# A graph network of four layers on one core: the order of all five engines' queues written anew

## The chip, the core and the metric

One core of one Trainium2 chip. The time is that of the device for one execution, in microseconds (us), as the median of several runs; a profiled execution gives the trace. TensorE (PE) multiplies, VectorE (DVE), ScalarE (ACT) and GpSimd (POOL) work elementwise, SyncE (SP) issues the transfers. Each engine does its own queue in order; a semaphore tells one engine that another is done.

## What is computed

128 graphs with 128 nodes and 128 features, in float32. Four layers of different kind, each on the normalised and rectified `x`, and each added to `x`:

```python
h = jnp.maximum(_layernorm(x, axis=-1), 0.0)
x = x + _L0_gnn_ref(h, adj, nodemask, W, b)        # relu(D (A+1) D (h W + b))
h = jnp.maximum(_layernorm(x, axis=-1), 0.0)
x = x + _L1_gnn_ref(h, adj, gamma, beta, ...)      # softplus(xn W_self + (1 - S A S) xn W_neigh)
h = jnp.maximum(_layernorm(x, axis=-1), 0.0)
x = x + _L2_gnn_ref(h, adj, weight, bias)          # D A D (h W) + b
h = jnp.maximum(_layernorm(x, axis=-1), 0.0)
x = x + _L3_gnn_ref(h, adj, ...)                   # below
```

The last layer is the largest. It has a convolution of one tap and one of 17 taps along the nodes, each with a batch norm; messages `relu(x W_msg + b)` mixed by `exp(-dist)` times the mask, which is `adj`; and a gated unit with the gates `r`, `z` and `n` over both results and `h`.

## The kernel before

Four graphs (`G = 4`) make one group, so there are 32 groups, and a tile of a group is 128 x 512. The whole program is one loop written out: `steps` calls each engine's `body(k, ...)` for k from -4 to 40. In a body each step works on the group `k + a`, where `on[a]` says whether that group exists. So a body holds steps of several groups that follow each other through the layers, at most nine groups apart, and the order of the statements in `body` is the order of the engine's queue. There is no scheduler at run time: what stands first in a queue goes first, and a step that waits holds up all that stands behind it.

Names that the steps below use, in the order in which one group goes through them:

- **Loads.** SyncE loads `x_in` (features), `adj_in` (to sum its rows, `deg`) and `adj_b` (in blocks, which VectorE transposes to `adj_t`).
- **Layer 0.** VectorE's `st0` and `mv0` (mean and variance), `pin0`; GpSimd raises to the power -0.5 (`rs0`, `rsd`); VectorE's `r0d`, `nm0`; ScalarE's `xh0`; TensorE transposes it to `bank_a`, ScalarE's `h0t`, TensorE's product with `w0`, VectorE's `y0`, TensorE's product with `adj_t` (`a0`), `t0`, `u0`, `x1`.
- **Layer 1.** `st1`, `mv1`, `nm1`, `cc` on ScalarE, `stc`, `mvc`, `pin1`, GpSimd's `q1`, `nmq`, ScalarE's `z1`; TensorE transposes it to `bank_a`, ScalarE's `z1t`; TensorE's products with `w1n` (then VectorE's `y1`) and `w1ns` (then ScalarE's `self1`), the product with `adj_t` (`a1`), `pre`, then `sp_a`, `sp_l`, `sp`, `x2`.
- **Layer 2.** `st2`, `mv2`, `pin2`, `rs2`, `r2d`, `nm2`, ScalarE's `h2`, TensorE's product with `adj_t` (`a2`), ScalarE's `z2t`, the product with `w2_sb` into `bank_c`, VectorE's `x3`.
- **Layer 3.** `st3`, `mv3`, `pin3`, GpSimd's `rs3`, VectorE's `nm3`, ScalarE's `xh3`; TensorE transposes it to `bank_a`; ScalarE's `ht_hi` and `ht`, VectorE's `ht_lo`. Products of this layer are split: three matmuls with high and low parts. The first convolution (`c1`, `c1_hi`, `c1_lo`), the taps `taps_p`, `taps_q`, `taps_r` of the second (9, 8 and 9 of them, three matmuls each), the distances (`mp`, `dl`, `dr`, `dlt`, `drt`, one matmul of 512 columns), `m3`, the product of `msg` and `m3` (`a3`), `xn_hi`, `xn_lo`, `he`, `ho`, `cv`, `xc_hi`, `xc_lo`, and the gates in `GR`, `GZ`, `GI`, `GH`; `ge`, `rz`, `rn`, `vn`, `ne`, `nq`, `hd`, `zd`, `ot`.
- **Result.** The last layer works on features by nodes. VectorE turns `ot` in blocks of 32 (`xt`), SyncE swaps the blocks of `x3` by 16 transfers (`swap_blocks`, into `x3b`), GpSimd adds them to `x4`, SyncE writes it in four transfers.

Constants are made in the first bodies: ScalarE rounds all split weights (`w_hi`), VectorE takes the difference in two halves (`low_weights`, tile `w_lo`).

`bank_a` takes in turn the transposes of `xh0`, of `z1`, of `xh3`, and the products with `w0` and `w1n`, so each of them also waits for the reader of the one before.

Of the kernel before, what the change touches and what calls it, by code (L numbers as in the profile page):

```python
# [1067 lines left out]
```

## Time and profile before

| | us |
|---|---|
| median of 3 runs | 953.22 |
| lowest and highest run | 952.87 to 953.71 |
| profiled execution | 952.01 |
| its span, first to last instruction | 950.2 |
| TensorE busy | 876.9 |
| ScalarE busy | 840.1 |
| VectorE busy | 832.7 |
| GpSimd busy | 376.2 |
| chain that ended last, share of TensorE | 58% |

The span is what the trace covers; the execution takes a little longer than its span. The busy time of TensorE is counted to the modelled end of each matmul, and matmuls overlap, so the distance from start to start tells more than the duration. A row such as `bank_a<-ident,xh x4` is four matmuls of one group, written to the tile ahead of the arrow. Buffer numbers are left out in the profile: `x` can be `x1`, `x2` or `x3`, `xh` is `xh0` or `xh3`, `nm` is `nm0` to `nm3`, `rs` likewise. An idle time stands in brackets behind a row with what ended it.

### The profile page before, as it was taken

What the parts mean: (1) busy time and instruction counts of PE and PEld (TensorE: products, weight loads), DVE (VectorE), ACT (ScalarE), POOL (GpSimd) and SP (SyncE); (2) the same over time, 40 slices, a digit from 0 to 9 for tenths busy, and PEclk for the clock granted to TensorE, in tenths of its full rate; (3) what the DMA queues carried; (4) which work ended last, traced back from release to release, by engine and by line L of the source; (5) the groups of instructions that cost most, each with busy time, mean ns of one, the idle gap of its engine ahead of it and who ended that gap; (6) DMA issues with size and microseconds to landing.
All of it is one profiled execution on the core that took longest, in us unless ns stands there. A gap on an engine that the chain in (4) does not pass through costs nothing.

```text
span 950.2 us, 19936 instructions
## 1 busy us (share of the span) xinstructions
PE 876.9 (92%) x6240; PEld 810.4 (85%) x6240; DVE 832.7 (88%) x3186; ACT 840.1 (88%) x1922; POOL 376.2 (40%) x335
## 2 busy tenths in 40 slices
PE   2348999999999999999999999999999999999984
PEld 1348999999999999999999999999999989999873
DVE  4577899999999999999999999999999999988654
ACT  2548999999999999999999999999999999999753
POOL 4144333444443434444433434444334344433211
PEclk9959999999999999999999999999999999999998
DMA  7111222123322221333222113332221133221203
GB/s 178 33 34 34 42 43 44 30 47 57 57 55 53 53 43 27 55 57 56 54 52 55 36 32 56 57 57 53 54 53 36 33 56 58 48 33 15 30 12 44
DMA packets 245386, 45.64 MB, mean 48 GB/s; under 512 B 210848, under 2 KB 245024, under 8 KB 245152
## 3 DMA queue, kind: packets, MB, share of 16 engines
q1 hardware_dynamic: 245280, 44.37, 25.2%
q8 instruction: 49, 0.80, 0.4%
q14 instruction: 57, 0.47, 0.2%
HBM read 27.54 MB, written 8.39 MB: 38 GB/s over the span
## 4 chain that ended last, share of the span: by engine, by line
PE 58%; DVE 24%; ACT 7%; POOL 5%; issue 4%; SPq 1%; DMA 0%; POOLq 0%; DVEq 0%; ACTq 0%
PE bank_c L899 7%; PE bank_conv L906 6%; PE bank_conv L907 6%; PE bank_conv L908 6%; DVE st L646 5%; ACT xh L456 4%; PE bank_a L893 4%; POOL rs L439 4%; PE bank_a L899 4%; PE bank_hn L899 3%; PE bank_rb L941 3%; DVE x L705 3%; DVE stc L646 2%; DVE mv L652 2%; PE bank_rb L906 2%
## 5 line engine op out<-in xcount | busy, mean ns | idle before, releaser
L407 POOL TENSOR_TENSOR x2b<-x,b_bc 128x512 f32<-128x512 f32 x32 | 41.0, 1283 | 320.5 <-DVE x L809 320.5
L906 PE MATMUL bank_conv<-c_hi,w_hi 128*128 128x264 f32 (+1 forms) x544 | 161.8, 297 | 1.7 <-DVE c_lo L790 1.7
L907 PE MATMUL bank_conv<-c_lo,w_hi 128*128 128x264 f32 (+1 forms) x544 | 156.7, 288 | 0.0
L908 PE MATMUL bank_conv<-c_hi,w_lo 128*128 128x264 f32 (+1 forms) x544 | 156.4, 288 | 0.0
L906 PEld LDWEIGHTS bank_conv<-c_hi,w_hi 128*128 128x128 f32 x544 | 102.7, 189 | 7.5 <-DVE c_lo L790 2.1
L907 PEld LDWEIGHTS bank_conv<-c_lo,w_hi 128*128 128x128 f32 x544 | 103.0, 189 | 2.9
L908 PEld LDWEIGHTS bank_conv<-c_hi,w_lo 128*128 128x128 f32 x544 | 102.8, 189 | 0.0
L906 PE MATMUL bank_conv<-cs_hi,w_hi 128*128 128x256 f32 x288 | 84.7, 294 | 0.0
L646 DVE BATCH_NORM_STATS2 st<-x 128x6 f32<-128x128 f32 x384 | 83.0, 280 | 0.2
L907 PE MATMUL bank_conv<-cs_lo,w_hi 128*128 128x256 f32 x288 | 82.5, 286 | 0.0
L908 PE MATMUL bank_conv<-cs_hi,w_lo 128*128 128x256 f32 x288 | 82.2, 285 | 0.0
L899 PE MATMUL bank_c<-y,adj_t 128*128 128x128 f32 x512 | 69.5, 280 | 4.1 <-DVE y L796 4.1
L439 POOL TENSOR_TENSOR rs<-pin,neg_half 128x4 f32<-128x4 f32 x32 | 45.9, 1435 | 60.6 <-DVE pin L717 60.6
L899 PEld LDWEIGHTS bank_c<-y,adj_t 128*128 128x128 f32 x512 | 64.3, 196 | 4.8 <-DVE y L796 4.8
L456 ACT ACTIVATE xh<-x,nm,rs 128x128 f32<-128x128 f32 x128 | 52.8, 483 | 14.7 <-DVE nm L728 14.7
L422 POOL TENSOR_TENSOR q<-pin,neg_half 128x4 f32<-128x4 f32 x32 | 32.5, 1017 | 82.5 <-DVE pin L666 82.5
L893 PE MATMUL bank_a<-ident,xh 128*128 128x128 f32 x256 | 40.2, 281 | 24.6 <-ACT xh L456 24.4
L893 PEld LDWEIGHTS bank_a<-ident,xh 128*128 128x128 f32 x256 | 29.1, 143 | 36.6 <-DVE y L734 20.0
L456 ACT ACTIVATE h<-x,nm,r2d 128x128 f32<-128x128 f32 x128 | 52.8, 483 | 5.6 <-DVE nm L867 5.4
L652 DVE BATCH_NORM_AGGREGATE mv<-st 128x2 f32<-128x6 f32 x512 | 49.0, 158 | 8.7 <-issue 0.6
L427 POOL TENSOR_TENSOR rsd<-pind,neg_half 128x8 f32<-128x8 f32 x32 | 52.4, 1636 | 9.8 <-DVE dm L674 8.3
L907 PEld LDWEIGHTS bank_conv<-cs_lo,w_hi 128*128 128x128 f32 x288 | 54.5, 189 | 1.4
(210 smaller groups left out, 3107.4 us busy)
## 6 DMA issues: line engine op xcount, KB each, us to landing
adj_in<-in_adj SPq DMA_DIRECT2D x32, 256.0 KB, 3.6
x_in<-in_x SPq DMA_DIRECT2D x32, 256.0 KB, 3.0
adj_b<-in_adj SPq DMA_DIRECT2D x128, 64.0 KB, 3.1
x3b<-x SPq DMA_DIRECT2D x512, 16.0 KB, 1.9
out<-x SPq DMA_DIRECT2D x128, 64.0 KB, 2.6
w_raw<-in_conv_t SPq DMA_DIRECT2D x1, 1088.0 KB, 5.5
w_raw<-in_ih_t SPq DMA_DIRECT2D x1, 384.0 KB, 5.5
w_raw<-in_hh_t SPq DMA_DIRECT2D x1, 192.0 KB, 5.2
```

The costliest lines, as they stand in the source:

```text
L407: nc.gpsimd.tensor_tensor(x2b[:], x2[:], b2_bc[:].unsqueeze(1).broadcast_to([P, G, P]), ALU.add).then_inc(S["x2b_done"], 1)
L422: nc.gpsimd.tensor_tensor(q1[:], pin1[:], neg_half[:, 0:G], ALU.pow).then_inc(S["q1_done"], 1)
L427: nc.gpsimd.tensor_tensor(rsd[:], pind[:], neg_half[:], ALU.pow).then_inc(S["rsd_done"], 1)
L439: nc.gpsimd.tensor_tensor(rs3[:], pin3[:], neg_half[:, 0:G], ALU.pow).then_inc(S["rs3_done"], 1)
L456: last = nc.scalar.activation(dst[:, g], src[:, g], func, bias=shift[:, g:g + 1], scale=scale[:, g:g + 1])
L646: last = nc.vector.bn_stats(st[:, g], src[:, g])
L652: last = nc.vector.bn_aggr(mv[:, g], st[:, g])
L893: last = nc.tensor.transpose(dst[:, g], src[:, g], ident[:])
L899: last = nc.tensor.matmul(dst[:, g], lhs(g), rhs(g), start=True, stop=True)
L906: nc.tensor.matmul(dst, w_hi[:, w], hi, start=start, stop=False)
L907: nc.tensor.matmul(dst, w_hi[:, w], lo, start=False, stop=False)
L908: return nc.tensor.matmul(dst, w_lo[:, w], hi, start=False, stop=stop)
```

## The change

The queues of TensorE, ScalarE, VectorE, GpSimd and SyncE are put in another order. No instruction is added or taken away, no tile gets another size, and no product is formed in another way. Where the new order lets a step overtake a reader that was safely ahead before, there is a new wait: `ht` and `rz` on ScalarE wait for `hd` and `zd` of an earlier group, `msg` is waited for ahead of `a3`, and `dlt` ahead of `a2`. A wait of `s_in` for `y1` goes. The start of a body is another one too, so that `on[3]` can be `on[2]` for the same step; this alone changes nothing in a queue.

The core of the diff (SyncE, GpSimd, and one place each of ScalarE, VectorE and TensorE):

```diff
 SyncE
-                if on[-3]:
-                    sp.wait_ge(S["x3_done"], k - 3)
-                    wait(sp, S["x4_done"], k - 7)
+                if on[-2]:
+                    sp.wait_ge(S["x3_done"], k - 2)
+                    wait(sp, S["x4_done"], k - 6)
...
 GpSimd
+                if on[4]:
+                    pool.wait_ge(S["pind_done"], 2 * (k + 4))
+                    wait(pool, S["dm_done"], k + 3)
+                    wait(pool, S["bb_done"], k + 3)
+                    nc.gpsimd.tensor_tensor(rsd[:], pind[:], neg_half[:], ALU.pow).then_inc(S["rsd_done"], 1)
...
 ScalarE
+                if on[-1]:
+                    act.wait_ge(S["nl_done"], k - 1)
+                    nc.scalar.activation(nq[:], ne[:], ACT.Exp, bias=ln2[:], scale=-1.0).then_inc(S["nq_done"], 1)
+                if on[1]:
+                    act.wait_ge(S["ht_psum"], k + 1)
+                    nc.scalar.activation(ht_hi[:, p], XA[:], ACT.Relu).then_inc(S["ht_hi_done"], 1)
+                    act.wait_ge(S["ht_psum"], k + 1)
+                    wait(act, S["hd_done"], k - 1)
+                    nc.scalar.activation(ht[:, p], XA[:], ACT.Relu).then_inc(S["ht_done"], 1)
...
 TensorE
+                if on[3]:
+                    wait(pe, S["dlt_done"], k + 2)
+                    pe.wait_ge(S["h2_done"], k + 3)
+                    per_graph(GR, lambda g: h2[:, g], lambda g: adj_t[:, (s + 2) % 4, g]).then_inc(S["a2_done"], 1)
...
+                if on[4]:
+                    pe.wait_ge(S["z1_done"], k + 4)
+                    transposes(XA, z1).then_inc(S["z1t_psum"], 1)
```

GpSimd's order in one body was `x2b`, `rs2`, `crs`, `he`, `q1`, `rsd`, `x4`, `ho`, `rs3`, `rs0`; now it is `rsd`, `rs0`, `x2b`, `rs2`, `crs`, `ho`, `he`, `x4`, `q1`, `rs3`. SyncE's was: swaps of `x3`, `x_in`, `out`, `adj_in`, `adj_b`; now it is swaps, `adj_b`, `out`, `x_in`, `adj_in`, and the swaps are those of a group one later.

TensorE, in the middle of the program, from the product with `w2_sb` to the transposes of `xh3`, in the order before. The rows left out are taps and the rest of each group of four:

```order
L899 MATMUL bank_c<-w2_sb,z2t 128x128 [waits z2t_done]
...
L893 MATMUL bank_a<-ident,z1 128x128 [waits z1_done]
...
L980 MATMUL bank_rb<-drt,dlt 128x512 [waits drt_done,dlt_done]
...
L899 MATMUL bank_a<-w1n,z1t 128x128 [waits z1t_done]
...
L899 MATMUL bank_in<-m3,msg 128x128 [waits m3_done]
...
L906 MATMUL bank_rb<-ht_hi,w_hi 128x512 [waits ht_lo_done]
...
L893 MATMUL bank_a<-ident,xh3 128x128 [waits xh3_done,y1_done]
```


And in the new order, from the transposition of `dr` on:

```order
L1022 MATMUL bank_rb<-ident,dr 128x128 [waits r_lo_done]
L908 MATMUL bank_conv<-c1_hi,w_hi 128x256 [waits peb_done,pea_done]
...
L901 MATMUL bank_c<-w2_sb,z2t 128x128 [waits z2t_done]
...
L1032 MATMUL bank_rb<-drt,dlt 128x512 [waits drt_done,dlt_done]
...
L895 MATMUL bank_a<-ident,z1 128x128 [waits z1_done]
...
L908 MATMUL bank_conv<-cs_hi,w_hi 128x256
...
L901 MATMUL bank_a<-w1n,z1t 128x128 [waits z1t_done]
...
L908 MATMUL bank_conv<-cs_hi,w_hi 128x256
...
L901 MATMUL bank_in<-m3,msg 128x128 [waits msg_done,m3_done]
...
L895 MATMUL bank_a<-ident,xh3 128x128 [waits xh3_done,y1_done]
```


The distance matmul has moved ahead of five `taps_q` and five `taps_r`, the transposes of `z1` stand later, three taps ahead of `w1n`, and the product of the gate `r` with `ht` no longer stands ahead of the transposes of `xh3`. `a2`, `w2` and the gates' products with `ht` and `xc` have moved too.

ScalarE around `xh3`, before:

```order
L563 ACTIVATE ne<-ne 128x512 [waits ne_done]
L566 ACTIVATE msg<-mp 128x512 [waits mp_done]
L569 ACTIVATE nq<-ne,ln2 128x512 [waits nl_done]
L572 ACTIVATE bank_rb<-bank_rb 128x512 [waits dist_done]
L577 ACTIVATE z1t<-bank_a,vec 128x512 [waits z1t_psum]
L456 ACTIVATE xh0<-x_in,nm0,r0d 128x128 [waits x_loaded_1,nm0_done]
...
L456 ACTIVATE xh3<-x3,nm3,rs3 128x128 [waits nm3_done]
...
L587 ACTIVATE xn_hi<-bank_in 128x512 [waits a3_done]
L590 ACTIVATE ht_hi<-bank_a 128x512 [waits ht_psum]
L592 ACTIVATE ht<-bank_a 128x512 [waits ht_psum]
```


And now, from `xh0` on:

```order
L454 ACTIVATE xh0<-x_in,nm0,r0d 128x128 [waits x_loaded_1,nm0_done]
...
L575 ACTIVATE ne<-vn,gb 128x512 [waits vn_done]
L454 ACTIVATE z1<-cc,nmq,q1 128x128 [waits nmq_done]
...
L581 ACTIVATE bank_rb<-bank_rb 128x512 [waits dist_done]
L583 ACTIVATE msg<-mp 128x512 [waits mp_done]
L588 ACTIVATE z1t<-bank_a,vec 128x512 [waits z1t_psum]
L591 ACTIVATE ne<-ne 128x512 [waits ne_done]
L454 ACTIVATE xh3<-x3,nm3,rs3 128x128 [waits nm3_done]
...
L462 ACTIVATE nq<-ne,ln2 128x512 [waits nl_done]
L465 ACTIVATE ht_hi<-bank_a 128x512 [waits ht_psum]
L468 ACTIVATE ht<-bank_a 128x512 [waits hd_done,ht_psum]
```


`xh0` has left the place between `z1t` and `xh3` and stands ahead of `z1`; `nq` has moved from ahead of `z1t` to behind `xh3`; `ht` has a wait for `hd`. `h2` has moved ahead of `dlt` and the two `pe_sb` (not in these rows).

VectorE from `x3` to `nm3`, before:

```order
L705 SCALAR_TENSOR_TENSOR x3<-bank_c,crs,x2b 128x128 [waits x3b_loaded_1,w2_done]
...
L710 TENSOR_SCALAR pin0<-mv0 128x4 [waits mv0_done]
L646 BN_STATS st3<-x3 128x6 [waits x3_done]
...
L652 BN_AGGR mv3<-st3 128x2 [waits st3_done]
...
L717 TENSOR_SCALAR pin3<-mv3 128x4 [waits mv3_done]
L720 SCALAR_TENSOR_TENSOR hd<-nq,ht 128x512 [waits nq_done]
L723 TENSOR_TENSOR m3<-bank_rb,adj_t 128x512 [waits ex_done]
L728 SCALAR_TENSOR_TENSOR nm3<-mv3,rs3 128x4 [waits rs3_done]
L731 TENSOR_REDUCE deg<-adj_in 128x4 [waits adj_loaded_1]
L734 TENSOR_TENSOR y1<-bank_a,s_in 128x512 [waits w1n_done]
L738 SCALAR_TENSOR_TENSOR zd<-hd,rz 128x512 [waits hd_done,rz_done]
```


And now:

```order
L786 SCALAR_TENSOR_TENSOR x3<-bank_c,crs,x2b 128x128 [waits x3b_loaded_1,w2_done]
...
L791 TENSOR_SCALAR pind<-deg 128x4 [waits deg_done]
L794 SCALAR_TENSOR_TENSOR nmq<-mvc,q1 128x4 [waits q1_done]
L645 BN_STATS st3<-x3 128x6 [waits x3_done]
...
L645 BN_STATS st0<-x_in 128x6 [waits x_loaded_0]
...
L651 BN_AGGR mv3<-st3 128x2 [waits st3_done]
...
L806 TENSOR_SCALAR deg0<-deg0 128x4 [waits pind_done]
L809 TENSOR_SCALAR pin3<-mv3 128x4 [waits mv3_done]
L812 TENSOR_REDUCE deg<-adj_in 128x4 [waits adj_loaded_1]
L815 TENSOR_REDUCE cin<-adj_t 128x4 [waits adj_t_done]
L820 SCALAR_TENSOR_TENSOR nm3<-mv3,rs3 128x4 [waits rs3_done]
L823 TENSOR_TENSOR m3<-bank_rb,adj_t 128x512 [waits ex_done]
```


`st0` has come between `st3` and its aggregate `mv3`, `pin0` and `hd` have left, and `deg` and the sum `cin` now stand ahead of `nm3`. `hd` now stands behind `y1`.

## Rows read from the trace of the kernel before

**Rows 1.** The page's head: the span and the busy time of each engine.

```profile
span 950.2 us, 19936 instructions
...
PE 876.9 (92%) x6240; PEld 810.4 (85%) x6240; DVE 832.7 (88%) x3186; ACT 840.1 (88%) x1922; POOL 376.2 (40%) x335
```

**Rows 2.** Windows, one body: length; PE, PEld, DVE, ACT, POOL busy (instructions); clock; DMA share, GB/s.

```profile
450.91:478.08 27.17, 26.90 (x197) 24.98 (x196) 25.69 (x100) 25.98 (x61) 11.58 (x10) 1.00 0.27 50
```

**Rows 3.** Waits in 205 to 749 us, 20 bodies: total us, times, longest.

```profile
PEld bank_a L893 <- DVE y L734: 12.3, 18, 0.8
...
PEld bank_c L899 <- ACT z2t L557: 3.8, 20, 0.2
```

**Rows 4.** Timeline of TensorE: start, us, instruction and count, idle time before.

```profile
450.91 0.60 PE L893 MATMUL bank_a<-ident,xh 128*128 128x128 f32 x4
...
469.68 0.60 PE L893 MATMUL bank_a<-ident,z 128*128 128x128 f32 x4
...
472.93 1.05 PE L899 MATMUL bank_a<-w1n,z1t 128*128 128x128 f32 x8
...
474.95 0.39 PE L907 MATMUL bank_rb<-ht_lo,w_hi 128*128 128x512 f32 x1
...
475.83 0.63 PE L893 MATMUL bank_a<-ident,xh 128*128 128x128 f32 x4 [0.27 <-ACT xh L456]
```

**Rows 5.** Timeline of ScalarE in the same body.

```profile
451.54 0.60 ACT L467 ACTIVATE h0t<-bank_a 128x512 f32<-128x512 f32 x1
...
469.33 0.62 ACT L563 ACTIVATE ne<-ne 128x512 f32<-128x512 f32 x1
...
470.38 0.71 ACT L569 ACTIVATE nq<-ne,ln 128x512 f32<-128x512 f32 x1
...
471.51 0.76 ACT L577 ACTIVATE z1t<-bank_a,vec 128x512 f32<-128x512 f32 x1
472.17 1.64 ACT L456 ACTIVATE xh<-x_in,nm,r0d 128x128 f32<-128x128 f32 x4
474.04 1.65 ACT L456 ACTIVATE xh<-x,nm,rs 128x128 f32<-128x128 f32 x4 [0.23 <-DVE nm L728]
```

**Rows 6.** Timeline of VectorE in the same body.

```profile
463.27 0.57 DVE L862 TENSOR_SCALAR pind<-deg 128x4 f32<-128x4 f32 x1
...
469.22 1.12 DVE L705 SCALAR_TENSOR_TENSOR x<-bank_c,crs,x2b 128x128 f32<-128x128 f32 x4
470.25 0.58 DVE L710 TENSOR_SCALAR pin<-mv 128x4 f32<-128x4 f32 x1
...
472.25 0.69 DVE L720 SCALAR_TENSOR_TENSOR hd<-nq,ht 128x512 f32<-128x512 f32 x1
...
473.84 0.16 DVE L728 SCALAR_TENSOR_TENSOR nm<-mv,rs 128x4 f32<-128x4 f32 x1 [0.31 <-POOL rs L439]
```

**Rows 7.** Timeline of GpSimd in the same body.

```profile
463.07 0.75 POOL L419 TENSOR_TENSOR he<-ht,pe_sb 128x256 f32<-128x256 f32 x1
...
468.82 1.29 POOL L433 TENSOR_TENSOR x<-xt,x3b 128x512 f32<-128x512 f32 x1
...
472.42 1.39 POOL L439 TENSOR_TENSOR rs<-pin,neg_half 128x4 f32<-128x4 f32 x1 [1.61 <-DVE pin L717]
```

**Rows 8.** TensorE's first matmul of the first convolution for groups 2, 29 and 32.

```profile
97.84 0.47 PE L906 MATMUL bank_conv<-ht_hi,w_hi 128*128 128x512 f32 x1
...
832.25 0.48 PE L906 MATMUL bank_conv<-ht_hi,w_hi 128*128 128x512 f32 x1
...
910.67 0.50 PE L906 MATMUL bank_conv<-ht_hi,w_hi 128*128 128x512 f32 x1 [1.90 <-DVE ht_lo L758]
```

**Rows 9.** Timeline of ScalarE near the end.

```profile
896.19 0.28 ACT L543 ACTIVATE dlt<-bank_rb 128x128 fp32r<-128x128 f32 x1 [1.18 <-PE bank_rb L953]
896.37 1.64 ACT L456 ACTIVATE h<-x,nm,r2d 128x128 f32<-128x128 f32 x4
```

**Rows 10.** Timeline of SyncE's queue: the block swaps of one group.

```profile
465.95 11.20 SPq L330 DMA_DIRECT2D x3b<-x  x16
```

More of the change, by code:

```diff
@@ new lines, in body @@
+                if on[1]:
+                    dve.wait_ge(S["c_done"], k + 1)
+                    bn(cc, stc, S["stc_done"])
+                if on[3]:
+                    wait(dve, S["sin_done"], k + 2)
+                    dve.wait_ge(S["deg_done"], k + 3)
+                    nc.vector.tensor_scalar(deg0[:], deg[:], 0.0, None, ALU.is_equal).then_inc(S["deg0_done"], 1)
+                if on[1]:
+                    dve.wait_ge(S["stc_done"], k + 1)
+                    aggregate(stc, mvc, S["mvc_done"])
@@ L664, in body @@
+                if on[3]:
+                    dve.wait_ge(S["deg0_done"], k + 3)
+                    nc.vector.tensor_tensor(pind[:, 4:8], deg[:], deg0[:], ALU.add).then_inc(S["pind_done"], 1)
                 if on[1]:
@@ L935, in body @@
                 if on[1]:
-                    if k < 2:
-                        pe.wait_ge(S["loads_weights"], N_WEIGHTS * 16)
-                    pe.wait_ge(S["ht_done"], k + 1)
-                    wait(pe, S["ge_done"], k)
-                    for g in range(G):
-                        last = nc.tensor.matmul(MSG_S[:, g // 2, g % 2], ht[:, p, g], w_msg_se, start=True, stop=True)
-                    last.then_inc(S["msg_psum"], 1)
-                    taps_p(1, 9).then_inc(S["convp_done"], 1)
@@ L969, in body @@
[L969 to L981 removed]
+                    taps_r(5, 8)
@@ L1031, in body @@
                     per_graph(XC, lambda g: adj_t[:, (s + 3) % 4, g], lambda g: y0[:, g]).then_inc(S["a0_done"], 1)
+                if on[2]:
+                    if k < 2:
+                        pe.wait_ge(S["loads_weights"], N_WEIGHTS * 16)
+                    pe.wait_ge(S["ht_done"], k + 2)
+                    wait(pe, S["ge_done"], k + 1)
+                    for g in range(G):
+                        last = nc.tensor.matmul(MSG_S[:, g // 2, g % 2], ht[:, q, g], w_msg_se, start=True, stop=True)
+                    last.then_inc(S["msg_psum"], 1)
@@ new lines, in body @@
+                if on[3]:
+                    pe.wait_ge(S["z2t_done"], k + 3)
+                    per_graph(XC, lambda g: z2t[:, g], lambda g: w2_sb[:]).then_inc(S["w2_done"], 1)
+                if on[2]:
+                    pe.wait_ge(S["dlt_done"], k + 2)
+                    pe.wait_ge(S["drt_done"], k + 2)
+                    nc.tensor.matmul(flat(XB), dlt[:], flat(drt), start=True, stop=True).then_inc(S["dist_done"], 1)
+                    taps_q(3, 8)
+                    pe.wait_ge(S["cs_lo_done"], k + 2)
+                    pe.wait_ge(S["pea_done"], k + 2)
+                    pe.wait_ge(S["peb_done"], k + 2)
+                    taps_r(0, 5)
```

566 lines of the change are left out of this document (266 added, 300 removed).

## The prediction

> **What bounds the kernel now.** I read the page's busy times first. TensorE is busy 876.9 of 950.2 us [rows 1]; ScalarE and VectorE are busy too, so the second view is the windows over one body of the loop. From one first matmul of the `xh0` transposes to the next it is 27.17 us, with TensorE at 26.90, ScalarE at 25.98 and VectorE at 25.69, and the granted clock at 1.00, which is 2.4 GHz [rows 2]. All three are nearly full, so a wait on any one can reach another, but TensorE is the fullest. Third, the waits of the middle of the run: in 20 bodies TensorE's weight loads for the transposes wait 12.3 us, put down to VectorE's `y` but ended at the last by ScalarE's `xh` [rows 3, 4], and those of `z2t` 3.8 us [rows 3]. The last two matmuls of 512 columns ahead of the transposes of `xh3` begin at 474.95 and 0.23 later, and each holds its place for 0.23, so TensorE is ready at 474.95 + 0.46 = 475.41; the transposes start at 475.83 [rows 4]. That is 0.42 to 0.43 us in a body; `z2t` costs 3.8 / 20 = 0.19 of weight load, of which I count 0.14 on the path, as part of a weight load always lies beside the matmul before it. The 0.43 is made so: ScalarE does `z1t`, then `xh0` (four pieces, 1.64), then waits 0.23 for `nm3`, then `xh3`, 474.04 + 1.65 = 475.69 [rows 5]. `nm3` waited 0.31 for GpSimd's `rs3` [rows 6, 7]. So a body is 27.17 = 26.60 of TensorE's work + 0.57 of waits. That 26.60 is the floor for any order; nothing in the change alters an instruction.
>
> **The change, part by part.** It adds and removes no work; each queue keeps its instructions. What matters is whether the new order has waits of its own. I laid the new body out, with starts to starts as in the trace: 0.37 us for a tap (three matmuls; 469.68 to 472.93 is four transposes 0.45, the distance matmul 0.24 and seven taps, so 2.56 / 7), 0.89 for a product per graph, 0.70 for three matmuls of 512, 0.45 for four transposes [rows 4].
>
> *First place: z1 to xh3.* TensorE now transposes `z1` at the body's end, then runs three taps, the product with `w1n`, one tap and `msg` by `m3`, and then transposes `xh3`. From the start of `z1`'s transposes this is 0.45 + 1.11 + 0.89 + 0.37 + 0.89 = 3.71 us; `w1n` is reached after 1.56. On ScalarE `xh0` has left the gap: `z1t`, the logarithm of `ne`, `xh3`. ScalarE can begin 0.63 after the transposes do, as `h0t` at 451.54 after 450.91 [rows 4, 5]; `z1t` ends 0.76 later, and with the hand-over that is 1.39 to 1.5 against 1.56: slack about 0.1. The logarithm starts at 0.63 + 0.66 = 1.29 and leaves the engine 0.53 later (its busy time is 0.62, of which 0.09 overlaps the next), so `xh3` starts at 1.82, and it ends at 3.47; with the 0.14 that passed between 475.69 and 475.83 it is 3.61 against 3.71 [rows 4, 5]. Slack 0.1 again. The 0.43 goes, and the next late thing is this same chain, by a hair.
>
> *Second place: x3 to nm3.* `xh3` may start 1.82 after `z1`'s transposes only if `nm3` is there. In the trace `x3` starts at 469.22 and `nm3` ends at 474.00: 4.78 us [rows 6]. Now `st0` (0.78) stands between `st3` and its aggregate, but `pin0`, which took 0.58 there, is gone: about 5.0. TensorE's work from the end of `w2`'s product to the `z1` transposes is 0.24 + ten taps, 3.94, so `xh3` may start at 5.76; `x3` starts 0.2 to 0.4 after the product. 5.0 + 0.4 = 5.4: slack 0.4. `z2t` is now cast 0.2 after its product, before `drt`, while TensorE does one transpose and three taps (1.22): a cast of this size takes 0.60, as `h0t`, so it needs 0.2 + 0.60 + 0.05 = 0.85. That wait goes too; `drt` follows `z2t` and ends about 0.2 before the distance matmul.
>
> *Third place: nq, hd, ht.* `nq` moves behind `xh3`, `hd` behind it on VectorE, and ScalarE's `ht` now waits for `hd`. Behind `ht` on ScalarE stand `self1`, `xn_hi`, `h0t` and `xc_hi`, and TensorE's transposes of `xh0` wait for `ht`. Times after `z1`'s transposes: `nq` 3.38 to 4.09, `hd` 4.12 to 4.81 (0.69), `ht` 4.84 to 5.43 [rows 5, 6]; TensorE reaches the `xh0` transposes at 3.71 + 0.45 + 0.89 + 0.89 = 5.94. Slack 0.4. Cost nothing, covered by the `w1ns` and `a1` products; without that cover up to 0.4 of it would show.
>
> *Queues.* On SyncE the sixteen block swaps of `x3b`, 11.20 us [rows 10], move ahead of `adj_b` and `out`. `x_in` is asked for when `x1` is done and read by `st0` some 8 us later; the swaps are by far the most of the queue's work, with about 5 us more for the eight other blocks and the two whole loads, 16 of 26.6, so it reaches `x_in` with 9 us to spare. Nothing. On GpSimd `ho`, `he` and `x4` now run one after another, about 2.8 us.
>
> *The port.* A `TENSOR_SCALAR` of four elements took 0.57 us on VectorE where `nm3`, as small, takes 0.16; it started at 463.27 and ended at 463.84, and GpSimd's `he` ran 463.07 to 463.82 [rows 6, 7]. The reverse shows in `rs3`: it starts while `hd` runs and takes 1.39. In the new order `deg0` falls beside `x4` (1.29). I put its delay at 0 to 1.3; I take 0.4, from where I place the two, and it lies before `x3`, which waits for TensorE by then, so it costs nothing. The Trainium skill, "SBUF — State Buffer", section "Who interferes with whom", says VectorE and GpSimd take turns on a shared port pair, whole instructions at a time, and that such a VectorE operation waits for the GpSimd one to end. By it the delay could be all of `x4`, and the sum would be that of the port rival below; by the rows alone it is the 0.4. The trace agrees with the rule at 463.84.
>
> *Fill.* TensorE's order in the first bodies is the same. VectorE reaches `y0` of group 1 about 1.1 us sooner (the transposition of group 2's `adj_t` no longer stands ahead), and `h2` of group 1 comes before `cc` of group 2. But the `w_lo` work stays ahead of `nm3`, and `nmq` of group 2 now stands behind the first half of it. I come to `xh3` of group 1 0.7 us sooner (`nm3` then follows the second half of `w_lo` at once, and no longer waits for `rs3`), and `c1` of group 1 lies a little later behind `sp_a`: -0.8 in all up to the second first convolution, between -2 and +2.
>
> *Middle.* From the second to the 29th first convolution it is 832.25 - 97.84 = 734.4 us for 27 bodies, 27.20 each [rows 8]. The new body I put at 26.60 + 0.07 (two slacks of 0.1 are not always kept), and leave 1 us in all for the irregular bodies that the mean holds now: 27 x 26.67 + 1 = 721.1. Minus 13.3.
>
> *Drain.* From the 29th to the 32nd first convolution it is 910.67 - 832.25 = 78.4. There ScalarE's `h2` of group 32 stands behind `dlt`, which waits 1.18 for TensorE [rows 9]; in the new order `h2` is ahead of `dlt`, and TensorE's product with it comes before the seven taps. I count 26.6 + 26.2 + 22.7 = 75.5, and give back 0.5: minus 2.4. The tail after it is a chain in both, and stays.
>
> Sum: 950.2 - 0.8 - 13.3 - 2.4 = 933.7 of span. The profiled execution took 952.01, 1.81 more than its span, and the median of the runs is 953.22, 1.21 above it: 933.7 + 1.81 + 1.21 = 936.7. I say 936.5.
>
> **The rivals.** *Half of it* (24 in 100): the slacks of 0.1 are not kept, and the body waits 0.3 at `w1n` and `xh3`. For: ScalarE and VectorE are 95% full. Against: both slacks are on one chain whose pieces all have rows. 27 x 0.23 = 6.2 more: 943. *A new wait by the port* (5 in 100), on the slow side: `deg0` waits for all of `x4`, then `mvc`, `pin1`, `q1`, `nmq` and `z1` come late, and TensorE waits at the transposes of `z1`. Its slack is some 0.3; 1.29 - 0.3 = 1.0 a body would be 27.6, 27 x 0.4 = +11 against today, less 3 for the ends: 961. It is slower than before once the wait passes 0.57 + 3.2 / 27 = 0.69 a body. Against: `x3` between them waits for TensorE anyway. *The order does nothing* (4 in 100): the 0.57 comes back in other waits of the same size, and only the ends gain or lose: 950 to 955. *More than forecast* (7 in 100): fill and drain each give 2 more: 932.
>
> **How the numbers follow.** The forecast has 60 in 100: 933.5 to 940. The range takes in the half case and most of the better one: 931 to 945. A difference under about 0.2% can't be told from none here. Faster 0.92, same 0.03, slower 0.05.
>
> **What would show it.** A body of 26.6 to 26.75 in the windows; no wait of TensorE for `xh` above 0.1 a body; `ne` by the logarithm directly ahead of `xh3`; `hd` ended before `ht` could start. Wrong if the body stays at 27.1 with another name on the wait, most likely `z1` or `xh`, or if the gain sits in the ends and not in the middle.

## The result, and the profile after

| | before | after |
|---|---|---|
| median, us | 953.47 (4 runs, 952.87 to 953.93) | 929.88 (4 runs, 929.24 to 930.27) |
| span of the profiled execution, us | 950.2 | 927.5 |

The ratio is 0.9752, with an interval of 0.9735 to 0.9769. The forecast was 936.5 within 931 to 945: direction and place were right, but the time lies 1.1 us below the range.

The page's head and its chain of work, after. TensorE's share of the chain was 58% before.

```profile
span 927.5 us, 20061 instructions
...
PE 862.8 (93%) x6240; PEld 812.8 (88%) x6240; DVE 814.3 (88%) x3186; ACT 834.8 (90%) x1922; POOL 393.2 (42%) x335
...
PE 89%; DVE 3%; ACT 3%; issue 1%; POOL 0%; POOLq 0%; DVEq 0%; ACTq 0%
```

The window of one body, from one first convolution to the next, with the columns of [rows 2]:

```profile
442.53:469.02 26.49, 26.49 (x196) 25.12 (x195) 25.03 (x100) 25.78 (x62) 12.21 (x10) 1.00 0.29 54
```

TensorE is busy for all of it, and the body is 26.49 where it was 27.17. The waits of 205 to 749 us, where [rows 3] had two of TensorE's weight loads, now hold no row of TensorE at all. The longest ones are GpSimd's; below these, the two longest of VectorE and ScalarE:

```profile
DVE y L830 <- PE bank_a L901: 11.7, 20, 0.6
DVE x L786 <- PE bank_c L901: 5.9, 19, 0.3
ACT ht_hi L465 <- PE bank_a L895: 5.4, 20, 0.3
...
ACT dlt L549 <- PE bank_rb L1010: 5.2, 21, 0.2
```

The two engines wait for TensorE, and TensorE for nobody. The first matmuls of the first convolution, which answer to [rows 8], cut the time into stretches:

```profile
98.31 0.39 PE L908 MATMUL bank_conv<-ht_hi,w_hi 128*128 128x512 f32 x1
...
813.20 0.39 PE L908 MATMUL bank_conv<-ht_hi,w_hi 128*128 128x512 f32 x1
...
888.88 0.50 PE L908 MATMUL bank_conv<-ht_hi,w_hi 128*128 128x512 f32 x1 [1.21 <-DVE ht_lo L854]
```

| stretch | before | after | difference | forecast |
|---|---|---|---|---|
| start to group 2 | 97.84 | 98.31 | +0.5 | -0.8 |
| group 2 to 29, 27 bodies | 734.41 | 714.89 | -19.5 | -13.3 |
| group 29 to 32 | 78.42 | 75.68 | -2.7 | -2.4 |
| from there to the end of the span | 39.53 | 38.62 | -0.9 | 0 |

So the miss is the middle: 714.89 / 27 = 26.48 a body where 26.67 and 1 us in all were forecast.

TensorE from z2t to xh3, which answers to [rows 4]:

```profile
457.00 0.28 PE L910 MATMUL bank_conv<-c_hi,w_lo 128*128 128x256 f32 x1
457.11 1.05 PE L901 MATMUL bank_c<-w_sb,z2t 128*128 128x128 f32 x8
457.92 0.48 PE L1032 MATMUL bank_rb<-drt,dlt 128*128 128x512 f32 x1
...
461.94 0.60 PE L895 MATMUL bank_a<-ident,z 128*128 128x128 f32 x4
...
463.49 1.07 PE L901 MATMUL bank_a<-w1n,z1t 128*128 128x128 f32 x8
...
464.76 1.05 PE L901 MATMUL bank_in<-m,msg 128*128 128x128 f32 x8
...
465.66 0.60 PE L895 MATMUL bank_a<-ident,xh 128*128 128x128 f32 x4
466.09 1.06 PE L901 MATMUL bank_hn<-w1ns,z1t 128*128 128x128 f32 x8
```

And ScalarE in the same body, which answers to [rows 5]:

```profile
462.57 0.78 ACT L588 ACTIVATE z1t<-bank_a,vec 128x512 f32<-128x512 f32 x1
463.25 0.62 ACT L591 ACTIVATE ne<-ne 128x512 f32<-128x512 f32 x1
463.77 1.64 ACT L454 ACTIVATE xh<-x,nm,rs 128x128 f32<-128x128 f32 x4
465.31 0.71 ACT L462 ACTIVATE nq<-ne,ln 128x512 f32<-128x512 f32 x1
...
466.84 0.60 ACT L468 ACTIVATE ht<-bank_a 128x512 f32<-128x512 f32 x1
```

`xh3` ends at 463.77 + 1.64 = 465.41, 0.25 before TensorE takes it up, and `z1t` at 463.35, 0.14 before the product with `w1n` at 463.49. VectorE and GpSimd, which answer to [rows 6, 7]:

```profile
456.98 0.35 DVE L765 TENSOR_SCALAR deg<-deg 128x4 f32<-128x4 f32 x1
...
462.64 0.16 DVE L820 SCALAR_TENSOR_TENSOR nm<-mv,rs 128x4 f32<-128x4 f32 x1
...
466.05 0.69 DVE L840 SCALAR_TENSOR_TENSOR hd<-nq,ht 128x512 f32<-128x512 f32 x1
```

```profile
456.03 1.28 POOL L434 TENSOR_TENSOR x<-xt,x3b 128x512 f32<-128x512 f32 x1
...
461.59 1.01 POOL L440 TENSOR_TENSOR rs<-pin,neg_half 128x4 f32<-128x4 f32 x1 [2.69 <-DVE pin L809]
```

`nm3` ends at 462.80, nearly 1 us before `xh3` starts, and `rs3` takes 1.01 where it took 1.39 beside `hd` [rows 7]. `hd` ends at 466.74, and `ht` starts at 466.84 behind `ht_hi` (466.29 + 0.60): the added wait costs nothing.

### The profile page after: what moved, and what is told of

Same layout as the page of the kernel before. It is cut to its first block, busy times and chain, and to the rows that moved or that the text cites. A ratio compares the mean times of both kernels' runs of the same rounds, so it can differ in the third digit from the quotient of the medians.

```text
span 927.5 us, 20061 instructions
## 1 busy us (share of the span) xinstructions
PE 862.8 (93%) x6240; PEld 812.8 (88%) x6240; DVE 814.3 (88%) x3186; ACT 834.8 (90%) x1922; POOL 393.2 (42%) x335
## 3 DMA queue, kind: packets, MB, share of 16 engines
HBM read 27.54 MB, written 8.39 MB: 39 GB/s over the span
## 4 chain that ended last, share of the span: by engine, by line
PE 89%; DVE 3%; ACT 3%; issue 1%; POOL 0%; POOLq 0%; DVEq 0%; ACTq 0%
PE bank_conv L909 12%; PE bank_conv L908 11%; PE bank_conv L910 11%; PE bank_c L901 9%; PE bank_a L901 6%; PE bank_a L895 4%; PE bank_hn L901 3%; PE bank_rb L997 3%; PE bank_rb L901 3%; PE bank_in L901 3%; PE bank_z L908 2%; PE bank_z L910 2%; PE bank_rb L908 2%; PE bank_rb L910 2%; PE bank_z L909 2%; PE bank_rb L909 2%
## 5 line engine op out<-in xcount | busy, mean ns | idle before, releaser
L908 PE MATMUL bank_conv<-c_hi,w_hi 128*128 128x264 f32 (+1 forms) x544 | 158.7, 292 | 2.2 <-DVE c_lo L886 2.2
L409 POOL TENSOR_TENSOR rs<-pin,neg_half 128x4 f32<-128x4 f32 x32 | 45.0, 1406 | 156.1 <-DVE pin L668 156.1
L908 PE MATMUL bank_conv<-cs_hi,w_hi 128*128 128x256 f32 x288 | 87.5, 304 | 0.0
L423 POOL TENSOR_TENSOR crs<-cin,neg_half 128x8 f32<-128x8 f32 x32 | 67.8, 2119 | 21.5 <-DVE cin L717 21.5
L440 POOL TENSOR_TENSOR rs<-pin,neg_half 128x4 f32<-128x4 f32 x32 | 32.3, 1008 | 87.9 <-DVE pin L809 87.9
L454 ACT ACTIVATE z<-cc,nmq,q 128x128 f32<-128x128 f32 x128 | 52.3, 478 | 6.0 <-DVE nmq L794 6.0
L908 PEld LDWEIGHTS bank_conv<-cs_hi,w_hi 128*128 128x128 f32 x288 | 54.7, 190 | 0.0
L910 PEld LDWEIGHTS bank_conv<-cs_hi,w_lo 128*128 128x128 f32 x288 | 54.6, 190 | 0.0
```

Of the source, the lines that this page charges most:

```text
L409: nc.gpsimd.tensor_tensor(rs0[:], pin0[:], neg_half[:, 0:G], ALU.pow).then_inc(S["rs0_done"], 1)
L423: nc.gpsimd.tensor_tensor(crs[:, p], cin[:], neg_half[:, 0:8], ALU.pow).then_inc(S["crs_done"], 1)
L440: nc.gpsimd.tensor_tensor(rs3[:], pin3[:], neg_half[:, 0:G], ALU.pow).then_inc(S["rs3_done"], 1)
L454: last = nc.scalar.activation(dst[:, g], src[:, g], func, bias=shift[:, g:g + 1], scale=scale[:, g:g + 1])
L908: nc.tensor.matmul(dst, w_hi[:, w], hi, start=start, stop=False)
L910: return nc.tensor.matmul(dst, w_lo[:, w], hi, start=False, stop=stop)
```

## The experiments

Two questions stood: is it the place of `xh0` and `z2t` on ScalarE that took the waits away, and how much room is left; and where did the further 6 us come from. Bodies are the distances between first convolutions in the middle of each run. The kernels with `xh0` back, with `z2t` behind `drt` and with TensorE's new order alone ran once, so they have no interval.

**xh0 back between z1t and the logarithm,** in the changed kernel.

```diff
 ScalarE
-                if on[4]:
-                    act.wait_ge(S["nm0_done"], k + 4)
-                    act.wait_ge(x_loaded[q], (u + p + 2) * 16)
-                    scaled(xh0, x_in[:, q], r0d, nm0, S["xh0_done"])
...
                     nc.scalar.activation(z1t[:], ...
+                if on[4]:
+                    act.wait_ge(S["nm0_done"], k + 4)
+                    act.wait_ge(x_loaded[q], (u + p + 2) * 16)
+                    scaled(xh0, x_in[:, q], r0d, nm0, S["xh0_done"])
```

> The changed order with one step undone: ScalarE's xh0 stands again between z1t and the logarithm of ne, 1.56 us of issue. Theory A (TensorE's body of 26.47 has no wait because the chain z1 transposes, z1t, logarithm, xh3, xh3 transposes just fits, with 0.1 us to spare): each body gets 1.56 - 0.1 = 1.45 us longer, about 27.9, and the whole some 28 x 1.45 = 40 us, about 970. Rival B (the gain came from elsewhere, and ScalarE, which has some 0.7 us of idle time in a body, takes up part of it): a body of at most 27.3, the whole at most 955.

Measured: 970.66, body 27.95. TensorE at the transposes of `xh3`, by its timeline:

```profile
458.47 0.63 PE L895 MATMUL bank_a<-ident,xh 128*128 128x128 f32 x4 [1.28 <-ACT xh L454]
458.94 1.06 PE L901 MATMUL bank_hn<-w1ns,z1t 128*128 128x128 f32 x8
```

The first theory is right. This one step, put back, costs 1.47 a body, more than the 0.70 that the whole change won: here the logarithm of `ne` stands between `xh0` and `xh3` too, which it did not in the kernel before, so this is not the price of the old place in the old order.

**z2t behind drt,** in the changed kernel.

```diff
 ScalarE
-                if on[2]:
-                    act.wait_ge(S["a2_done"], k + 2)
-                    nc.scalar.activation(z2t[:], GR, ACT.Copy).then_inc(S["z2t_done"], 1)
...
+                if on[2]:
+                    act.wait_ge(S["a2_done"], k + 2)
+                    nc.scalar.activation(z2t[:], GR, ACT.Copy).then_inc(S["z2t_done"], 1)
```

> The changed order with z2t cast after drt again, as before the change. drt would start when its transposition is there, 1.0 to 1.1 us later z2t. Theory A: TensorE reaches the product with z2t 1.2 us after the transposition of dr and then waits 0.8 us in each body, with another 0.1 for the start after a gap; body about 27.4, whole 953 to 957. Rival B: z2t has slack and the order of the two is worth at most the 0.2 us that the trace of before showed as a wait: body 26.7 at most, whole 936 at most.

Measured: 960.35, body 27.45, so 0.97 more. The body is that of the first theory, but the time lies above its 953 to 957: of the 31.1 that the span is longer than after, the 27 bodies give 26.3, the stretch ahead of them 1.8 and the three behind them 2.9. TensorE's timeline, and its weight loads' after it:

```profile
471.51 0.28 PE L910 MATMUL bank_conv<-c_hi,w_lo 128*128 128x256 f32 x1
472.50 1.16 PE L901 MATMUL bank_c<-w_sb,z2t 128*128 128x128 f32 x8 [0.71 <-ACT z2t L568]
473.42 0.47 PE L1032 MATMUL bank_rb<-drt,dlt 128*128 128x512 f32 x1
```

```profile
472.50 0.97 PEld L901 LDWEIGHTS bank_c<-w_sb,z2t 128*128 128x128 f32 x8 [0.92 <-ACT z2t L568]
```

The idle time in brackets is 0.71, and the body lost 0.97. From start to start, the tap ahead of `w2` holds 0.99 here and 457.11 - 457.00 = 0.11 after, so 0.88 more; then the product itself holds 0.92 here and 0.81 after, so 0.11 more. 0.88 + 0.11 = 0.99, which is the 0.97 within the rounding of the rows. The same timeline of the changed kernel, weight loads:

```profile
457.00 0.98 PEld L901 LDWEIGHTS bank_c<-w_sb,z2t 128*128 128x128 f32 x8
```

There the weights are asked for 0.11 ahead of the product (457.00 and 457.11), and behind a wait at the same time as it (472.50 both). The lead of 0.11 is lost, and the product holds 0.11 more. A wait costs more than its gap. The trace agrees in this with the Trainium skill, "TensorE: Matmul & The Clock Gate", section "Step-by-step: what each phase is for": TensorE draws a weight load ahead of the matmuls that are under way, while matmuls keep their order.

**An added copy between z1t and the logarithm, small and large,** to measure the room that is left: 128 x 256 as shown, and 128 x 40. It computes nothing that is used; a tile `idle` of that size is added with it.

```diff
 ScalarE
+                if on[3] and k >= 2:
+                    nc.scalar.activation(idle[:, p], w_ms[:].rearrange("p w o -> p (w o)")[:, 0:256], ACT.Copy)
```

> The changed order with one extra ScalarE copy of 128x40, without any wait, between z1t and the logarithm of ne, about 0.12 us of issue. It changes no result. Theory A (0.1 us of slack on this chain): nothing or up to 0.05 us a body, 930 to 931.5. Rival B (no slack at all): 0.12 a body, 933.5. Rival C (slack of several tenths): exactly 930.

> The same with a copy of 128x256, about 0.32 us of issue. Theory A: 0.32 - 0.1 = 0.2 us a body plus up to 0.1 for TensorE's start after a gap, 28 bodies, 936 to 939. Rival C (slack of several tenths): 930.

Measured: small 930.92, ratio to before 0.977 [0.9753, 0.9786], body 26.54; large 936.91, 0.9832 [0.9817, 0.9847], body 26.73. The copies delay the logarithm and `xh3` by 0.13 (463.67 to 463.80) and 0.31 (466.41 to 466.72). TensorE in the large one:

```profile
467.92 1.05 PE L904 MATMUL bank_in<-m,msg 128*128 128x128 f32 x8
469.02 0.63 PE L898 MATMUL bank_a<-ident,xh 128*128 128x128 f32 x4
469.48 1.06 PE L904 MATMUL bank_hn<-w1ns,z1t 128*128 128x128 f32 x8
```

From `msg` to `xh3` it is 1.10 instead of 0.90: a delay of 0.31 shows as 0.20, so the slack is 0.11, as the prediction had it. The transposes hold 0.46 (469.48 - 469.02), which is 0.03 more, and 0.20 + 0.03 is the body's growth of 0.25 to within 0.02. In the small one that distance is 0.92, a gap of only 0.02, but the transposes then hold 0.47 instead of 0.43: 0.06 in all, the most of it for being late at all.

**Only the second place, in the kernel before.** `pin0` ahead of `cs_lo`, and `hd` behind `nm3` (so `rs3` runs without `hd` beside it), all else old.

```diff
 ScalarE
+                    wait(act, S["hd_done"], k)
...
 VectorE
+                if on[3]:
+                    dve.wait_ge(S["mv0_done"], k + 3)
+                    nc.vector.tensor_scalar(pin0[:], mv0[:, :, 1], LN_EPS, None, ALU.add).then_inc(S["pin0_done"], 1)
...
-                if on[3]:
-                    dve.wait_ge(S["mv0_done"], k + 3)
-                    nc.vector.tensor_scalar(pin0[:], mv0[:, :, 1], LN_EPS, None, ALU.add).then_inc(S["pin0_done"], 1)
...
-                if on[-2]:
-                    dve.wait_ge(S["nq_done"], k - 2)
-                    nc.vector.scalar_tensor_tensor(hd[:], nq[:], -1.0, flat(ht[:, q]), ALU.mult, ALU.add).then_inc(S["hd_done"], 1)
...
+                if on[-2]:
+                    dve.wait_ge(S["nq_done"], k - 2)
+                    nc.vector.scalar_tensor_tensor(hd[:], nq[:], -1.0, flat(ht[:, q]), ALU.mult, ALU.add).then_inc(S["hd_done"], 1)
```

> The order before the change, with two steps of VectorE moved: pin0, which stood beside GpSimd's ho and took 0.58 us, now stands ahead of cs_lo, and hd, beside which GpSimd's rs3 took 1.39 us, now stands behind nm3 (ht then waits for it, as in the changed order). Theory A (the chain x3, rs3, nm3 holds ScalarE's xh3 up by 0.23 to 0.3 us because of the two collisions, and ScalarE's queue sets the body of 27.17): xh3 starts as soon as xh0 is out, 0.25 to 0.3 earlier; body 26.9, whole 944 to 947, and rs3 takes 1.0. Rival B (the wait only moves to ht, or TensorE's order sets the body): body 27.1 to 27.2, whole 951 to 953.

Measured: 948.8, ratio 0.9957 [0.9943, 0.9972], body 27.01. It lies between the two theories. `rs3` took 1.02, `xh3` followed `xh0` at once (470.33 and 471.87), and TensorE's wait at the transposes fell from 12.3 [rows 3] to 5.4. But a wait of ScalarE's first `c1` for TensorE came up, and that of `z2t` stayed, by the waits in 205 to 749 us:

```profile
ACT c L473 <- PE bank_conv L909: 6.3, 21, 0.5
PEld bank_a L894 <- DVE y L735: 5.4, 17, 0.4
...
PEld bank_c L900 <- ACT z2t L557: 3.7, 20, 0.2
```

So 0.17 of the 0.70 a body is to be had by moving these two steps of VectorE alone.

**TensorE's new order alone, SyncE's old order alone, and SyncE's new order alone.** The orders of ScalarE, VectorE and GpSimd alone were not tried, as their waits fit only one another. Each of these kernels takes one queue from the other kernel, whole.

> The kernel before with only TensorE's queue in the new order; the other four queues stay old. Theory A (the gain comes from ScalarE's and TensorE's queues fitting each other): with the old ScalarE queue, z1t, xh0 and xh3 still follow each other, so from the start of z1's transposes xh3 ends 0.63 + 0.66 + 1.6 + 1.65 = 4.5 us later, and TensorE now has only 3.7 us of work between. It waits 0.8 to 0.9 there, body 26.5 + 0.9 = 27.3 to 27.4, 957 to 960 us. Theory B (TensorE's order by itself brings the gain, as z2t is covered and the distance product comes early): body 26.9 or less, under 947 us.

> The changed kernel with only SyncE's queue in the old order (swaps of the group before, then x_in, out, adj_in, adj_b). Theory A (the queue has room, so its order is worth nothing): 929 to 932 us, body 26.5. Rival (the swaps come too late for x4 with the old order, or adj_b one place later holds up adj_t): TensorE waits appear again, 935 us or more.

> The kernel before with only SyncE's queue in the new order. Theory A (in the kernel before, x4 is done before out is asked for, so no load stands behind a late x4 there, and the new order has nothing to win): 951 to 955 us, body 27.2. Rival (part of the 24 us that old_sp lost is there to be won in the kernel before too): 945 us or less.

TensorE's new order in the kernel before: 1092.96, bodies of 31.2 to 32.2. Both theories fall: its waits are far more than the one at `xh3` (205 to 749 us, 17 bodies; `bank_rb L899` is the product with `h2`):

```profile
PEld bank_rb L899 <- issue: 42.9, 17, 2.6
...
PEld bank_a L893 <- issue: 15.6, 17, 0.9
```

The largest, 42.9 / 17 = 2.5, is for `h2`, which the old ScalarE queue has behind `dlt` and `pe_sb`. I had followed one place only. The clock has a share in it too. Two bodies that follow each other, with the columns of [rows 2]:

```profile
456.95:488.16 31.21, 27.42 (x197) 25.13 (x196) 25.26 (x100) 26.19 (x61) 11.56 (x10) 1.00 0.23 44
488.16:520.20 32.04, 28.84 (x197) 26.48 (x196) 25.26 (x100) 26.18 (x61) 11.55 (x10) 0.95 0.23 42
```

In the second one, behind TensorE's idle time of 2.16 ahead of the product with `h2` at 503.36, the granted clock from 505 to 508 was 0.50, which is 1.2 GHz; the first one has the same idle time (2.14) and no fall. Bodies of 31.2 have 1.00 throughout, those of 31.9 to 32.2 have 0.95: 0.7 to 1.0 of such a body is the slower clock, and the other 4.0 over the kernel before are waits.

SyncE's old order in the changed kernel: 954.4 (953.25 to 960.67), ratio to before 1.0018 [1.0002, 1.0034]. **The whole gain is gone,** by one queue that I had put at nothing. The bodies between group 2 and 29 take 831.34 - 98.54 = 732.80, 17.9 more than after, and the end 7.0 more. The waits in 205 to 749 us, SyncE's queue and VectorE's timeline:

```profile
DVE deg L812 <- DMA adj_in<-in_adj: 32.8, 20, 2.9
```

```profile
467.13 1.96 SPq L364 DMA_DIRECT2D out<-x  x4
469.22 0.43 SPq L368 DMA_DIRECT2D adj_in<-in_adj  x1
```

```profile
472.33 0.69 DVE L812 TENSOR_REDUCE deg<-adj_in 128x4 f32<-128x512 f32 x1 [1.38 <-DMA adj_in<-in_adj]
```

`out` waits for `x4`, which in this kernel GpSimd does at 465.46, and the load of `adj_in` stands behind it. `deg` can start only 3.1 after the load is asked for, and it now stands ahead of `nm3` and `m3`; in the kernel before it stood behind them. In the new order `out` still stands ahead of `adj_in`, but it writes each group one body later (it waits for `x4_done` of k - 5 instead of k - 4), so it finds `x4` done: in the changed kernel `x4` ends at 430.8 and `out` starts at 440.87. SyncE's new order in the kernel before: 952.92, ratio 1.0001 [0.9991, 1.001]. There it has nothing to win, as expected.

**One step of that queue.** As the kernel with SyncE's old order, but `adj_in` ahead of `out`:

```diff
 SyncE
+                if on[4]:
+                    wait(sp, S["deg_done"], k + 2)
+                    sp.sem_inc(S["tick"], 1)
+                    sp.dma_start(adj_in[:, q], adj_g[k + 3]).then_inc(adj_loaded[q], 16)
                 if on[-4]:
                     sp.wait_ge(S["x4_done"], k - 4)
...
-                if on[4]:
-                    wait(sp, S["deg_done"], k + 2)
-                    sp.sem_inc(S["tick"], 1)
-                    sp.dma_start(adj_in[:, q], adj_g[k + 3]).then_inc(adj_loaded[q], 16)
```

> As old_sp, with one step of SyncE's old order moved: the load of adj_in goes ahead of the writes of out. Theory A (old_sp lost its 24 us because adj_in stood behind out, which waits for x4, so adj_in was asked for at 469.22 and deg waited for it until 472.33, with nm3 and m3 behind deg): adj_in is asked for near 462.4 behind x_in, no wait of deg, 929 to 932 us, body 26.5. Rival (the place of the swaps or of adj_b does it): 945 us or more, with waits of xh3 for nm3 still there.

Measured: 935.8, ratio 0.9826 [0.9811, 0.984]. The first theory is right for the middle: body 26.47, 812.88 - 98.01 = 714.87 for the 27, no wait of `deg`. The rest is at the end, where the span goes on for 45.4 after the last first convolution instead of 38.6. GpSimd's timeline has the reason:

```profile
928.74 1.26 POOL L434 TENSOR_TENSOR x<-xt,x3b 128x512 f32<-128x512 f32 x1 [10.10 <-DMA x3b<-x]
```

The old order asks for the swaps of a group one body later, so at the end the last ones stand behind `out` (914.90) and start at 917.16, and `x4` waits 10.10 for them. The rival had named the swaps, but in the loop, where they do nothing; the end I had left out. So SyncE's new order is worth 18 us in the loop and 7 at the end, and only together with the new orders of the others.

**The fill.** `w_lo` is made in two pieces of 2.4 and 2.6 us. First, the second piece moves from ahead of `nm3` of group 1 to ahead of its `ht_lo`:

```diff
 VectorE
-                if k == 1:
-                    low_weights(1)
...
+                if k == 1:
+                    low_weights(1)
```

> The changed order, with VectorE's second half of w_lo (2.55 us) moved from ahead of nm3 of the first group to ahead of ht_lo of the first group, where VectorE waits for ScalarE's ht. Theory: xh3 of the first group and all behind it come 2.0 to 2.5 us earlier; body unchanged; 927.5 to 928. Rival (another chain holds the first convolution, the one through z1 of group 2, whose nmq stands behind the first half): less than 1 us, 929 to 930.

Measured: 931.02, ratio to before 0.9768 [0.9749, 0.9786], no faster than after (929.88). The rival was right: `nmq` of group 2 stands behind the first piece, so `z1` of group 2, `w1n`, `y1` and then the transposes of `xh3` come in that chain. Two things blur it. In the profiled execution the fill ran 1.1 late before the moved piece came up (TensorE's product with `h2` of group 1 at 53.51 instead of 52.37). And in its new place the piece (68.10 to 70.65) holds `ht_lo` back to 70.57, where `ht` ends at 70.14. From that product to the first convolution of group 1 it is 19.43 instead of 19.94, so the move won 0.5. Second, in addition, `w_hi` on ScalarE goes to the end of the body ahead of its own, behind `z1t`, and the sum of the taps on VectorE from behind `ht_lo` to ahead of `y1`:

```diff
 ScalarE
-                if k == -1:
-                    act.wait_ge(S["w_sum_made"], 1)
-                    nc.scalar.activation(w_hi[:], w_raw[:], ACT.Copy).then_inc(S["weights_hi"], 1)
...
+                if k == -2:
+                    act.wait_ge(S["w_sum_made"], 1)
+                    nc.scalar.activation(w_hi[:], w_raw[:], ACT.Copy).then_inc(S["weights_hi"], 1)
...
 VectorE
+                if k == 0:
+                    sum_taps()
...
-                if k == 0:
-                    sum_taps()
```

> As the run before, and in addition the sum of the taps and ScalarE's rounding of the weights (3.9 us) are done in the second body, behind z1t of the first group, where ScalarE waits 3.7 us for TensorE, and no longer between pre and sp_a. Theory: another 3.0 to 3.9 us off the fill, 923.5 to 925. Rival (self1 and what follows it come late by the same amount): nothing more than the run before.

Measured: 926.16, ratio 0.9719 [0.9705, 0.9734]; the first convolution of group 1 starts at 68.16 instead of 72.31. That is 3.7 less than after, and falls short of the 923.5 to 925 of the theory. Third, the first piece of `w_lo` too, from ahead of `x3` to behind `nm3`, and `rs2` ahead of `bnr`:

```diff
 VectorE
-                if k == 1:
-                    bn_constants()
-                    low_weights(0)
...
+                if k == 1:
+                    bn_constants()
+                    low_weights(0)
...
 GpSimd
-                if k == -1:
-                    constants()
...
+                if k == -1:
+                    constants()
```

> As fill_both, with two more steps of the first bodies moved: the first half of w_lo (2.41 us on VectorE) goes from ahead of x3 of group 1 to behind nm3 of group 1, where VectorE waits 2.57 for the product with w1n, and GpSimd raises rs2 of group 1 ahead of bnr (0.67). Theory A (the chain rs2, x3, nmq, z1, w1n, y1 sets the fill): x3 of group 1 starts some 1.6 + 0.7 us sooner, z1 of group 2 follows its q1, and the first convolution of group 1 starts near 66 instead of 68.16, 923.5 to 925 us. Rival (another chain comes up, or w_lo then delays y1 by as much): within 0.5 of fill_both, 925.5 to 926.7 us.

Measured: 923.86 (923.48 to 924.55), ratio to before 0.9693 [0.9677, 0.971], with the first convolution of group 1 at 66.11. The first theory is right. It is the fastest of all, 6.0 under the changed kernel, and all of it is fill: the bodies are 26.50.

## Why the forecast was right, and where it failed

**The failed step is the floor.** "So a body is 27.17 = 26.60 of TensorE's work + 0.57 of waits. That 26.60 is the floor for any order." The two waits were found, and both went, but they were sized as gaps, 0.43 and 0.14. The gaps are right; what TensorE lost beyond them was put at nothing. At `z2t` the prediction even took something off, "as part of a weight load always lies beside the matmul before it": behind the wait just this is lost. What a wait took in the kernel before is seen from start to start:

```profile
467.69 0.29 PE L908 MATMUL bank_conv<-c_hi,w_lo 128*128 128x256 f32 x1
467.95 1.16 PE L899 MATMUL bank_c<-w_sb,z2t 128*128 128x128 f32 x8
468.87 0.36 PE L906 MATMUL bank_conv<-cs_hi,w_hi 128*128 128x256 f32 x1
...
476.30 1.06 PE L899 MATMUL bank_hn<-w1ns,z1t 128*128 128x128 f32 x8
```

At `z2t` the tap held 0.26 instead of 0.11 and the product 0.92 instead of 0.81: 0.26. At `xh3` the gap was 0.43, and the transposes [rows 4] held 476.30 - 475.83 = 0.47 instead of 0.43: 0.47. That is 0.73 against the 0.70 by which the usual body fell, 27.18 to 26.48; the difference is within the rounding of the rows. The two surcharges are 0.11 and 0.04. The floor was 0.12 too high (26.60 against 26.48). Over 27 bodies that is 3.3; the allowance of 0.07 a body for slacks not kept was not needed, 1.9; and the 1 us for irregular bodies neither. Together 6.2, and the middle missed by 19.5 - 13.3 = 6.2. The three experiments with a wait put in (`xh0`, `z2t`, the copies) show the same surcharge, 0.04 at the transposes and 0.11 at the product.

**Irregular bodies.** Before, three of the 27 were 27.46 to 27.54 long. In the one from 260.33 to 287.87, VectorE's `mvc` at 274.99 had an idle time of 0.40 put down to "issue", which passed on down to `xh3`: it waited 0.54 for `nm3` instead of 0.23. In the other two `xh3` waited 0.51 and 0.59 there, behind an idle time of VectorE's `mv` of 0.16 (390.35) and 0.50 (771.19). Such stalls of 0.2 to 0.3 are in the waits after, too, and no body of the 27 there is longer than 26.54; that the room on this chain takes them up is likely and not shown. What makes VectorE stall stays open.

**First place.** The step "`xh3` ends 3.61 against 3.71" held: the slack is 0.11. "`w1n` slack about 0.1" is 0.14 between end and start, but the hand-over has to come off that: the weights of this product are asked for at 463.41, 0.06 behind the end of `z1t`, and those that waited for `z2t` came 0.05 behind its end (472.45 and 472.50). They lead by 0.08 instead of 0.11, and the product holds 0.83. So this slack is used up, at a price of some hundredths. *Half of it*, the rival with 24 in 100, had TensorE wait 0.3 a body at these two places; no such wait shows in any body.

**Second place.** From `x3` at 458.20 to the end of `nm3` at 462.80 it is 4.60 (said: 5.0), and `rs3` no longer has `hd` beside it. Its effect alone, 0.17 a body, is in the run of the second place.

**Third place.** Right as written: `hd` ends 0.10 before `ht` starts, and nothing shows.

**Queues.** "Nothing" came out right for the change as a whole, but by luck, for the reason given is wrong. I added up how long the queue works and did not ask, of each load, what the step ahead of it waits for. SyncE's part of the change is needed: without it the other four win nothing.

**Port.** `deg0` took 0.35, against 0.13 of the second step on the same tile where nothing lies beside it (470.66 with SyncE's old order). `x4` ended at 456.03 + 1.28 = 457.31 and `deg0` at 457.33, so it waited for the end of `x4`, but only its last 0.3 lay beside. The loss of 0.2 stands ahead of `x3`, which waits 0.3 for TensorE, and costs nothing; the rival of 961 had the whole of `x4` beside it. That `deg0` was held to the end of `x4` agrees with the Trainium skill, "SBUF — State Buffer", section "Who interferes with whom".

**Fill.** Forecast -0.8, measured +0.5. "`nm3` then follows the second half of `w_lo` at once": it does, but that half itself starts later. VectorE before, then after:

```profile
62.24 2.55 DVE L641 TENSOR_TENSOR w_lo<-w_raw,w_hi 128x2304 fp32r<-128x2304 f32 x1
...
65.69 0.16 DVE L728 SCALAR_TENSOR_TENSOR nm<-mv,rs 128x4 f32<-128x4 f32 x1 [0.90 <-POOL rs L439]
```

```profile
63.28 2.55 DVE L640 TENSOR_TENSOR w_lo<-w_raw,w_hi 128x2304 fp32r<-128x2304 f32 x1
65.75 0.15 DVE L820 SCALAR_TENSOR_TENSOR nm<-mv,rs 128x4 f32<-128x4 f32 x1
```

The wait of 0.90 is gone, and the piece starts 1.04 later, behind `st0`, `deg` and `cin`, which have come ahead of it.

**Drain** was right (-2.7 for -2.4).

**The tail** "is a chain in both, and stays": it was put at zero and gave 0.9. From the last first convolution to TensorE's last matmul it is 936.89 - 910.67 = 26.22 before and 914.21 - 888.88 = 25.33 after, so all of the 0.9 is TensorE's, and the clock is the largest term of it. Before, TensorE had stood idle for 1.90 ahead of 910.67 and for 0.38 and 0.50 a little earlier, and from 912 to 914 the granted clock was 0.50, which is 1.2 GHz. The first fifteen matmuls of 512 columns took 915.82 - 910.67 = 5.15. After, the idle time is 1.21 (the row at 888.88), the clock stays at 1.00, and the same fifteen take 892.49 - 888.88 = 3.61. That is 1.54 less, of which the rest of the tail gives back 0.65; which of its steps do so was not followed. The prediction had no term for the clock.

## What to carry to other kernels

Size a wait of TensorE by the starts of the rows around it, in a body with the wait and in one without, since the idle time in brackets leaves out the lost lead of the weight load. When a queue is called harmless, ask of each of its steps which wait stands ahead of it and who needs what lies behind, for a sum of durations does not tell. And orders of queues come as a set: TensorE's taken alone gave 1093 us, SyncE's taken alone gave nothing.
